# Row and column scores in other PSUM banks, five copies and splits on other engines, and the store of the row maxima ahead of the stack loads

### What does this kernel compute?

```python
scores = jnp.einsum('bihd,bjhd->bhij', q, k) / jnp.sqrt(jnp.asarray(hd, x.dtype))
eb = edge_attr @ We + be
edge_tgt = edge_index[1]
col_bias = jnp.zeros((H, N), x.dtype).at[:, edge_tgt].set(eb.T)
scores = scores + col_bias[None, :, None, :]
attn = jax.nn.softmax(scores, axis=-1)
out = jnp.einsum('bhij,bjhd->bihd', attn, v).reshape(B, N, D)
```

### Which lines change?

- PSUM: `ps_row` gets two pairs of banks, `ps_col` two single banks. A row item is now two blocks with one signal and one reduction over both (128 x 1024 to 128 x 2), 16 per slot; a column item is one block with a signal and an exponential of its own (128 x 512), 32 per slot.
- The copies `xT`, `values` and `oT` go from VectorE to ScalarE, each at the same step, ahead of that step's exponentials.
- The two subtractions for the low parts go from VectorE to GpSimd, which did nothing in this stage.
- SyncE issues the store of the maxima between the stores of q and k and the stack loads, and the load of the maxima right behind the stack loads; it waits for the landing of both loads at the slot's end.
- TensorE gets waits that order the new writers of `ps_m` (`v_copied` in steps 1 and 5, `qk_rest` in step 7).

```diff
...
-        ps_row = s.banks("ps_row", [P, L])
-        ps_col = s.banks("ps_col", [P, 2, L])
+        ps_row = s.banks("ps_row", [P, 2, L])
+        ps_col = s.banks("ps_col", [P, L])
...
-        ROWS, COLS = HEADS * C, HEADS * C // 2
+        ROWS, COLS = HEADS * C, HEADS * C
...
                 if live(i, k + 1):
-                    m = (k + 1) % UNROLL
                     wait(sp, qk_low, through(i, k + 1))
...
+                if live(i, k - 1):
+                    wait(sp, pk_low, through(i, k - 1))
+                    sp.dma_start(peak_scr.rearrange("a (r p) -> r a p", p=P), peak_parts[:]).then_inc(peak_stored, 16)
+                if live(i, k + 1):
+                    m = (k + 1) % UNROLL
                     wait(sp, qk_stored, through(i, k + 1) * (16 * STACK_DMAS))
                     wait(sp, col_scored, before(i, k - 2) * COLS)
...
-                    wait(sp, stack_in[m], (round_of(i, k + 1) + 1) * (16 * STACK_DMAS))
+                if live(i, k - 1):
+                    m = (k - 1) % UNROLL
+                    wait(sp, peak_stored, through(i, k - 1) * 16)
+                    sp.dma_start(qs[m][PEAK:STACK, :, :].rearrange("a h t -> a (h t)"), peak_scr).then_inc(peak_in[m], 16)
+                    sp.sem_inc(passed, 1)
+                if live(i, k + 1):
+                    wait(sp, stack_in[(k + 1) % UNROLL], (round_of(i, k + 1) + 1) * (16 * STACK_DMAS))
...
                 if live(i, k - 1):
-                    m = (k - 1) % UNROLL
-                    wait(sp, pk_low, through(i, k - 1))
-                    sp.dma_start(peak_scr.rearrange("a (r p) -> r a p", p=P), peak_parts[:]).then_inc(peak_stored, 16)
-                    wait(sp, peak_stored, through(i, k - 1) * 16)
-                    sp.dma_start(qs[m][PEAK:STACK, :, :].rearrange("a h t -> a (h t)"), peak_scr).then_inc(peak_in[m], 16)
-                    wait(sp, peak_in[m], (round_of(i, k - 1) + 1) * 16)
+                    wait(sp, peak_in[(k - 1) % UNROLL], (round_of(i, k - 1) + 1) * 16)
...
-                wait(pe, row_maxed, before(i, k) * ROWS + (n - 1))
-                h, c = n // C, n % C
-                nc.tensor.matmul(ps_row[n % 2][:], qs[m][0:PEAK, h, c * P:(c + 1) * P], ks[m][0:PEAK, h, :],
-                                 start=True, stop=True).then_inc(row_scored, 1)
+                wait(pe, row_maxed, before(i, k) * STEPS + (n - 1))
+                h, c = n // 2, n % 2 * 2
+                for j in range(2):
+                    last = nc.tensor.matmul(ps_row[n % 2][:, j, :], qs[m][0:PEAK, h, (c + j) * P:(c + j + 1) * P],
+                                            ks[m][0:PEAK, h, :], start=True, stop=True)
+                last.then_inc(row_scored, 1)
...
             def col_item(i, k, n):
...
-                h, c = n // 2, n % 2 * 2
-                for j in range(2):
-                    last = nc.tensor.matmul(ps_col[n % 2][:, j, :], ks[m][:, h, (c + j) * P:(c + j + 1) * P],
-                                            qs[m][:, h, :], start=True, stop=True)
-                last.then_inc(col_scored, 1)
+                h, c = n // C, n % C
+                nc.tensor.matmul(ps_col[n % 2][:], ks[m][:, h, c * P:(c + 1) * P], qs[m][:, h, :],
+                                 start=True, stop=True).then_inc(col_scored, 1)
...
             def slot(i, k):
...
                     if live(i, k):
-                        row_item(i, k, step * 2)
-                        row_item(i, k, step * 2 + 1)
+                        row_item(i, k, step)
                     if live(i, k - 2):
-                        col_item(i, k - 2, step)
+                        col_item(i, k - 2, step * 2)
+                        col_item(i, k - 2, step * 2 + 1)
                     if step % 2 == 0:
...
                     if step == 1 and live(i, k + 1):
...
+                        wait(pe, v_copied, through(i, k))
...
                     if step == 5 and live(i, k - 1):
-                        wait(pe, row_maxed, through(i, k - 1) * ROWS)
+                        wait(pe, row_maxed, through(i, k - 1) * STEPS)
+                        wait(pe, v_copied, through(i, k))
...
                     if step == 7 and live(i, k - 3):
+                        wait(pe, qk_rest, through(i, k + 1))
...
             def slot(i, k):
...
+                    if step == 2 and live(i, k + 1):
+                        wait(act, turned, through(i, k + 1))
+                        wait(act, v_done, before(i, k + 1))
+                        nc.scalar.activation(xT[0:D, :], ps_m[0:D, :], ACT.Copy).then_inc(x_copied, 1)
                     if step == 4 and live(i, k + 1):
...
                         nc.scalar.activation(parts[:, 0, :], ps_m[:], ACT.Copy).then_inc(qk_high, 1)
+                    if step == 10 and live(i, k + 1):
+                        wait(act, v_done, through(i, k + 1))
+                        wait(act, o_done, before(i, k - 2) * 2)
+                        nc.scalar.activation(values[(k + 1) % UNROLL][:, :, :, 0:HD],
+                                             ps_m[:, 0:C * D].rearrange("p (c h x) -> p c h x", c=C, x=HD),
+                                             ACT.Copy).then_inc(v_copied, 1)
+                    if step == 14 and live(i, k - 3):
+                        wait(act, n_turned, through(i, k - 3))
+                        wait(act, out_done, before(i, k - 3))
+                        nc.scalar.activation(oT[0:D, :], ps_m[0:D, :], ACT.Copy).then_inc(n_copied, 1)
                     if step == 7 and live(i, k - 3):
                         copy_out(i, k - 3, 1)
...
                         copy_out(i, k - 2, 0)
                     if live(i, k - 2):
-                        n, h, c = step, step // 2 % QUAD, step % 2 * 2
-                        quad = n // (COLS // 2)
-                        wait(act, col_scored, before(i, k - 2) * COLS + n + 1)
-                        if n % (COLS // 2) == 0:
-                            wait(act, o_done, before(i, k - 2) * 2 + quad - 1)
-                        nc.scalar.activation(probs[quad][:, h, c:c + 2, :], ps_col[n % 2][:], ACT.Exp).then_inc(powered, 1)
+                        for n in (step * 2, step * 2 + 1):
+                            h, c = n // C % QUAD, n % C
+                            quad = n // (COLS // 2)
+                            wait(act, col_scored, before(i, k - 2) * COLS + n + 1)
+                            if n % (COLS // 2) == 0:
+                                wait(act, o_done, before(i, k - 2) * 2 + quad - 1)
+                            nc.scalar.activation(probs[quad][:, h, c, :], ps_col[n % 2][:], ACT.Exp).then_inc(powered, 1)
                     if step == 5 and live(i, k + 1):
                         wait(act, qk_rest, through(i, k + 1))
                         nc.scalar.activation(parts[:, 1, :], rest[:], ACT.Copy).then_inc(qk_mid, 1)
...
+
+        @block.gpsimd
+        def _(pool):
+            def slot(i, k):
+                if live(i, k + 1):
+                    wait(pool, qk_mid, through(i, k + 1))
+                    nc.gpsimd.tensor_tensor(parts[:, 2, :], rest[:], parts[:, 1, :], ALU.subtract).then_inc(qk_low, 1)
+                if live(i, k - 1):
+                    wait(pool, pk_mid, through(i, k - 1))
+                    nc.gpsimd.tensor_tensor(peak_parts[:, 2, :], peak_rest[:], peak_parts[:, 1, :],
+                                            ALU.subtract).then_inc(pk_low, 1)
+
+            pipe.run(pool, slot)
...
         @block.vector
...
             def slot(i, k):
...
                     if live(i, k):
-                        for n in (step * 2, step * 2 + 1):
-                            wait(vec, row_scored, before(i, k) * ROWS + n + 1)
-                            if n == 0:
-                                wait(vec, pk_done, before(i, k - 3))
-                            vec.tensor_reduce(peaks[k % UNROLL][:, n:n + 1], ps_row[n % 2][:], AX.X,
-                                              ALU.max).then_inc(row_maxed, 1)
+                        wait(vec, row_scored, before(i, k) * STEPS + step + 1)
+                        if step == 0:
+                            wait(vec, pk_done, before(i, k - 3))
+                        vec.tensor_reduce(peaks[k % UNROLL][:, step * 2:step * 2 + 2], ps_row[step % 2][:], AX.X,
+                                          ALU.max).then_inc(row_maxed, 1)
...
-                    if step == 2 and live(i, k + 1):
-                        wait(vec, turned, through(i, k + 1))
-                        wait(vec, v_done, before(i, k + 1))
-                        nc.vector.tensor_copy(xT[0:D, :], ps_m[0:D, :]).then_inc(x_copied, 1)
-                    if step == 6 and live(i, k + 1):
-                        wait(vec, qk_mid, through(i, k + 1))
-                        vec.tensor_tensor(parts[:, 2, :], rest[:], parts[:, 1, :], ALU.subtract).then_inc(qk_low, 1)
...
-                    if step == 8 and live(i, k - 1):
```

(18 more changed lines are left out.)

19 lines of the change are left out of this document (11 added, 8 removed).

### Where does the old version spend its time?

How to read it: one execution, slowest core, us unless ns; L and a number is a source line. 1 busy time by engine, 2 the same in 40 slices (tenths; PEclk the granted TensorE clock), 3 DMA queues, 4 the chain that set the end, 5 groups by cost and what they waited for, 6 DMA issues and landing times. The chain is left out here.

```text
span 6258.0 us, 70757 instructions
## 1 busy us (share of the span) xinstructions
PE 4666.2 (75%) x16963; PEld 2065.6 (33%) x16963; DVE 4827.8 (77%) x4907; ACT 3976.3 (64%) x4557; POOL 3479.9 (56%) x1783
## 2 busy tenths in 40 slices
PE   8901646778877778877788877658946999999568
PEld 5600212233333333333333333343312333333423
DVE  6787659999999999999999999351236787775543
ACT  2212658888888888888888888234532565566334
POOL 4413449999999999999999999300010000000011
PEclk9999769999999999999999999859976999999589
DMA  3300553333333333233333232100002222221000
GB/s 64 57 31 37 194 190 107 111 115 104 111 102 113 115 112 104 100 113 113 114 104 116 98 112 99 57 0 4 0 27 68 66 73 64 69 69 36 0 14 16
DMA packets 196808, 500.15 MB, mean 80 GB/s; under 512 B 49847, under 2 KB 85840, under 8 KB 190872
## 3 DMA queue, kind: packets, MB, share of 16 engines
q1 hardware_dynamic: 185624, 482.07, 24.0%
q0 software_dynamic: 6272, 9.98, 1.3%
q10 hardware_dynamic: 4588, 4.59, 0.2%
HBM read 395.07 MB, written 101.47 MB: 79 GB/s over the span
## 5 line engine op out<-in xcount | busy, mean ns | idle before, releaser
L1214 POOL TENSOR_TENSOR scan_hg<-scan_h,scan_guard 128x1024 f32<-128x1024 f32 x768 | 1800.5, 2358 | 36.7 <-DVE scan_h L1295 6.6
L1295 DVE TENSOR_TENSOR_SCAN scan_h<-scan_decay,scan_ps_b 128x1024 f32<-128x1024 f32 x768 | 1751.6, 2281 | 25.9
L961 PE MATMUL scan_ps_y<-scan_ch,ident 128*128 128x512 f32 x3072 | 1508.0, 615 | 26.1 <-issue 14.3
L1221 POOL TENSOR_TENSOR scan_ch<-scan_hg,scan_c_rows 128x1024 f32<-128x1024 f32 x512 | 1207.6, 2359 | 0.0
L1188 ACT ACTIVATE scan_guard<-scan_after,scan_bias,scan_A 128x1024 f32<-128x1024 f32 x768 | 918.4, 1235 | 305.1 <-POOL scan_hg L1214 301.6
L931 PE MATMUL scan_ps_b<-scan_bc,scan_sel 96*128 96x512 bf16 x1536 | 475.9, 392 | 693.3 <-DVE scan_h L1295 626.5
L1289 DVE TENSOR_TENSOR scan_ps_b<-scan_du,scan_ps_b 128x1024 f32<-128x1024 f32 x768 | 926.3, 1206 | 7.5 <-PE scan_ps_b L931 5.0
L1182 ACT ACTIVATE scan_decay<-scan_delta,scan_A 128x1022 f32<-128x1022 f32 x768 | 829.2, 1138 | 81.3 <-DVE scan_h L1295 68.4
L2217 DVE TENSOR_REDUCE attn_peaks<-attn_ps_row 128x1 f32<-128x512 f32 x1024 | 656.6, 686 | 227.7 <-PE attn_ps_row L2062 210.5
L961 PEld LDWEIGHTS scan_ps_y<-scan_ch,ident 128*128 128x128 f32 x3072 | 603.0, 197 | 564.4 <-issue 462.9
L2187 ACT ACTIVATE attn_probs<-attn_ps_col 128x1024 f32<-128x1024 f32 x512 | 522.1, 1022 | 400.8 <-PE attn_ps_col L2072 400.7
(11 more groups left out here) (378 smaller groups left out, 6849.1 us busy)
## 6 DMA issues: line engine op xcount, KB each, us to landing
scan_c_rows<-scratch_c SPq DMA_DIRECT2D x512, 512.0 KB, 3.7
scratch_q<-attn_parts SPq DMA_DIRECT2D x96, 192.0 KB, 3.0
attn_qs<-scratch_q SPq DMA_DIRECT2D x32, 576.0 KB
attn_ks<-scratch_k SPq DMA_DIRECT2D x96, 192.0 KB
scratch_bc<-pre_parts SPq DMA_DIRECT2D x16, 576.0 KB
target<-in_L_attn_edge_index SPq DMA_DIRECT2D x32, 256.0 KB, 3.6
scratch_u<-pre_u SPq DMA_DIRECT2D x16, 512.0 KB, 2.7
scratch_gate<-pre_gate SPq DMA_DIRECT2D x16, 512.0 KB, 3.4
```

Of the source, the lines that this page charges most:

```text
L961: last = nc.tensor.matmul(ps_y[:, q, :], w["ident"][:], ch[n % LAG][:, q, :], start=n == 0, stop=n == DST - 1)
L1214: nc.gpsimd.tensor_tensor(hg_of(n)[:], h[n % H_RING][:], guard[n % RING][:], ALU.mult).then_inc(multiplied, 1)
L1221: nc.gpsimd.tensor_tensor(ch[n % LAG][:], hg_of(n)[:], c_rows[c_slot(n)][:], ALU.mult).then_inc(pool_weighted, 1)
L1295: vec.tensor_tensor_scan(h[n % H_RING][:].rearrange("p s t -> p (s t)"), decay[n % RING][:].rearrange("p s t -> p (s t)"), ps_b[n % 2][:]. ...
```

### What were the times without the change?

| | |
|---|---|
| median of 3 runs | 6260.16 us |
| the profiled execution | 6259.83 us, its span 6258.0 us |
| busy in the span | TensorE 4666.2 us (75%), VectorE 4827.8 (77%), ScalarE 3976.3 (64%), GpSimd 3479.9 (56%) |
| granted clock of TensorE, whole span | 0.91 |
| the attention's reductions over row scores | 4736.1 to 5737.1 us |
| slots with all parts of the work (4826.75 to 5704.86 us) | 28 in 878.11 us |

### Faster or slower?

Change in run time: -1.6%.

The changed kernel takes **6158.97 us** (median of four runs, 6155.88 to 6160.56), the kernel before 6260.13 (6257.59 to 6262.52) beside it: a ratio of 0.9838 [0.9821, 0.9855]. That is 101 us or 1.6% less. The forecast was 6172 (6148 to 6235). The profiled execution took 6158.71 us, its span is 6156.9.

A forecast was written before the change was run, and what follows sets the result against it. TensorE was taken to set the pace, its clock deciding how much, the DMA wait at slot start being longest. 28 x (31.36 - 28.2) = 88, plus 5, less 5 for low clock: 88 off 6260, 6172 us (6148 to 6235).

The forecast's parts named there:

- the clock that was given back: Full slots: clock 1.00 for nearly all, with 5 us of the gain given back for some slots with low clock.
- ScalarE's waits: Short odd steps and step 8: second column blocks wait for exponentials, 0.8 us per slot in sum (ends 0 and 2.3).
- the floor of 27.4: Full slot at clock 1.00 without the slot-start wait and the row-bank waits: 29.69 - 1.0 - 1.3 = 27.4 us.
- S + 13.0, 18.4 and 27.1: Times in us after S, a slot's first rows: stores of q, stack loads issued, stack landed.
- the margin of 1.1: Next slot's start: stack landed at S + 27.1, wanted by first rows at S + 28.2, 1.1 us to spare.
- The early end for the maxima's load: Slot's end: the maxima's load lands with the stack at S + 27.1, not at S + 29.0.
- the 0.7 us that were estimated from the page: Maxima's load: by the skill's queue rules, three rows come 13th on three engines, landing 0.7 us after the stack.
- rival 3: Full slots: spread waits for ScalarE pull TensorE's clock down, 33.1 us per slot, 6304 us; chance 0.07.
- Start, drain, rest: Outside full slots: first column scores gain some 3 us, two slots ahead some 2 each, drain loses 2; together -5.
- the two waits: TensorE per slot: first, 1.0 us at its start for the maxima's rows; second, 1.3 us on single row banks for VectorE.
- the other end: Alternative durations: exponential 511 or 686 ns instead of 597, reduction twice the present 686 instead of 1.21 us.
- Rival 1: Slot's start: the DMA wait stays and clock is still lost, 30.4 us per slot, 6227 us; chance 0.15.

The follow-up runs named there:

- e1_sp_only: Kernel before with only SyncE's new order (store of the maxima ahead of the stack loads, their load behind): 6186.61 us, ratio 0.9878.
- e5_fill: Kernel before with four more matmuls per slot in place of the wait at the slot's start: 6231.22 us, ratio 0.9939.
- e10_old_sp_fill: Changed kernel with SyncE's old order, plus eight more matmuls in each sequence's first row pair: 6239.35 us, ratio 0.9954.

### Why was the prediction right, and where it was not?

The forecast was 13 us too high. Of these 28 x (28.2 - 27.79) = 11.5 are the slot and 5 the clock that was given back; the 3.8 us lost in the rest of the program stand against them.

- **The slot.** Predicted 28.2 us, measured 27.63, and 27.79 with the turns of the loop. The difference is in two terms. ScalarE's waits were put at 0.8: they are some 0.05 in each of the other short steps, 0.28 in step 6 and nothing extra in step 8, about 0.5 in all, as a pair of exponentials (593 ns each) is through in 1.07 to 1.09 us. And the floor of 27.4 was 0.2 too high: the transposed maxima of step 5 cost 0.11 us (5161.26 to 5161.37), the rest of its old distance was another wait for VectorE, which the earlier trace rows don't show as such (the row block at 5150.10 starts 0.06 behind the end of a reduction at 5150.04).
- **The DMA chain.** Stores, stack loads and landing were put at S + 13.0, 18.4 and 27.1; they came at 12.70, 18.06 and 26.7. The landing was put 0.4 us too late and the slot 0.6 us too long, so the margin of 1.1 was nearly right (0.90 here, 0.82 in the median). The early end for the maxima's load was right to 0.2 us. The Trainium skill (DMA: Bandwidth & Descriptors, "Queues, rings and completion order" and the section on why a DMA increments its semaphore by 16) would have the rows of the maxima behind the stack on three engines. The trace agrees in the number of engines: its records hold 52 semaphore increments for the four stack loads, 13 each if they are alike, 4 for the load of the maxima and 16 for each store, which fits 12 and 3 engines with one increment by the issuer, and 16 engines without; of the 4, one comes 0.4 us behind the issue and three at 5177.89 to 5178.33. The trace does not bear out the 0.7 us that were estimated from the page: the load of the maxima lands 0.2 us behind the stack in this slot and in the median of the 28 slots at the same time as it. Which engine carried what is not in the records.
- **The clock.** Taken as 1.00 in nearly all slots, it is 1.00 in all of them, so the 5 us given back were not due. That the long wait and not the short ones goes with the low clock was argued in the prediction, and e1_sp_only, e5_fill and e10_old_sp_fill show it. The Trainium skill has two sections on this in TensorE: Matmul & The Clock Gate. "A second HAM failure mode: psum-queue depth-cycling" was rival 3. The trace doesn't bear it out here: with single column banks, pairs of row banks and waits of 0.04 to 0.28 us between 512-column matmuls the clock stays at 1.00. "HAM oscillation — how this bites in real kernels" has a wait for a DMA in each round of a loop let the clock fall each time. The runs show this in part: with waits of 0.8 to 3.0 us (1.2 in the mean) 17 of 28 slots have a low stretch, with 2.2 in the mean 27 of 28, and matmuls in the place of the wait took nearly all of them away (e5_fill, e10_old_sp_fill). Waits of the same 0.8 to 0.9 us stand before both kinds of slot, so a single wait's length does not decide it.
- **Start, drain, rest.** Put at 5 us less in sum. The start gave 8.8 and the drain took 3.8, which is 5.0, with some luck: 2.0 of the 8.8 lie ahead of the first rows, where the starts of the profiled executions differ by 10 us. The 3.8 us lost in the rest of the program were in no term and are within its spread from one profiled execution to the next.
- **The restart of the loop** was in no term either: 0.6 to 0.9 us in five of the 28 slots, 3.8 us in all. The earlier trace rows had shown it on VectorE (`issue` 10.4), and the prediction made nothing of it.
- **The step that does not hold by itself** is the treatment of the two waits as independent: "Without both the slot has 29.69 - 1.0 - 1.3 = 27.4 us", on the reading "So TensorE sets the pace". In the kernel before, the loop through the DMAs set the pace. The sum holds for the whole change only. Alone, the first wait is worth 1.0 us a slot and all the clock besides (76 us). The second alone would have been worth nothing in a loop of DMAs of 29.7 us, and in fact made the kernel 76 us slower (6262.65 to 6339.05). The price of rival 3, a slot at 33.1 us, is nearly the one that both kernels with the old order and the new banks paid (33.8 and 33.9), by the DMA's wait instead of ScalarE's. Had SyncE's edit been left out of the change, the same sum would have promised a gain where there is a loss.
- **The durations.** Exponential 593 ns (597 taken), reduction over two banks 1224 (1210), GpSimd's low part 1162 (1303). The first two lay near the row chosen, not near the other end; the third is a longer operation than its row's (128 x 512 for 96 x 512) and still took 0.14 us less. ScalarE's busy time of 23.7 us counted each operation at its full length; exponentials in a row overlap, and it is 20.8.
- **A slip in a sum.** Rival 1's "28 x 1.0 + 5 = 32" is 33, as its 6227 has it.

### What carries over to other kernels?

Before adding up waits, follow each wait's releaser back until it comes to the engine that waited: if each part of that loop starts when the one ahead of it ends (here 12.3 + 5.3 + 8.7 + 1.5 + 1.9 = 29.7 us, none with slack), only what shortens the loop counts, and every other saving lands in its wait. Price such a wait at what it costs in clock too, which was here more than the wait itself (by an estimate 28 slots by 1.67 us, 47, beside 28 by 1.0), and take it away first. What is left without a wait can then be ruled by small things that the long wait had covered, such as a restart of 2 us at the turn of a loop: idle time put down to `issue` on an engine with slack is worth a look beforehand.

### What did the runs show of the hardware that was not expected?

- A reduction over 128 x 1024 across two PSUM banks takes 1224 ns and leaves one maximum for each bank; two reductions of 128 x 512, 686 ns each, took 1.29 us when they followed each other. So the pair saves a signal and a wait rather than VectorE's time.
- Added matmuls can shorten a kernel: 112 of them in the full slots took 35 us off their 878, with 85 us less of low clock.
- At a turn of a loop VectorE (before) and ScalarE (now) start some 2 us late without a wait in the trace; with a body of twice the length TensorE starts 2.91 and 2.21 us late at its two turns.
